# Edges counted for each 16 targets in the prelude, node degrees taken from the work items on GpSimd

### Which function is being tuned?

```python
edge_index = jnp.stack([src, dst])
x = _layernorm(x + _L0_gnn_ref(x, edge_index, W, b))       # GCN: below
x = _layernorm(x + _L1_gnn_ref(x, src, dst, ...))          # attention over edges, gated skip
x = _layernorm(x + _L2_gnn_ref(x, edge_index, ...))        # attention over heads
x = _layernorm(x + _L3_gnn_ref(x, ..., edge_index))        # mean of neighbours, two products
# _L0_gnn_ref, with self loops added to src and dst:
deg = jax.ops.segment_sum(jnp.ones_like(dst), dst, N)
dinv = jax.lax.rsqrt(deg)
agg = jax.ops.segment_sum((x @ W)[src] * (dinv[src] * dinv[dst])[:, None], dst, N)
return jax.nn.relu(agg + b)
```

### Which lines change?

The prelude counts edges by window of 16 targets (8 windows in each of 26 tiles): 26 matmuls of a 128x128 table of windows, 16 columns of edges at a time, against 416 columns of the tile table, written out at the third and fourth pair; VectorE picks the blocks that belong together and adds them. The layout takes its prefix sums from these. Node degrees are counted from the gathered items, on GpSimd: for each of the 16 places of a window a comparison and a sum by halving over the 128 edges of an item; five matmuls behind the build add the items up by node. Root, reciprocal and scaling of the projected rows stand behind the build too. The projection on TensorE is written out and no longer a loop.

```diff
@@ -264,12 +264,25 @@
-        win_d = within(aux, 0, [IP, IC, P])
+        win_d = within(acc[1], 1664, [IP, IC, P])
+        lane8_i = within(acc[1], 6512, [P, 2], I32)
+        lane8 = within(acc[1], 6514, [P, 2])
+        same_row = within(acc[1], 6516, [P, P // WIN * 2])
+        win_sums = within(acc[1], 6540, [P, NT])
+        own_rows = within(aux, 512, [P, P // WIN * 2, NT])
+        win_hot = mask[:].rearrange("p s g d -> p (s g d)").bitcast(BF16)[:, 0:NW * (P // WIN)]
+        span_i = within(acc[1], 2304, [IP, 2, IC], I32)
+        span_parts = within(acc[1], 2314, [IP, 2, IC])
+        same_cell = within(ring, 960, [IP, 2, IC, P])
+        item_deg = within(acc[1], 2324, [IP, WIN, IC])
+        item_win = within(acc[1], 2404, [IP, IC, P // WIN])
+        item_tile = within(acc[1], 2444, [IP, IC, NT])
+        item_node = within(acc[1], 2574, [IP, IC, P // WIN, WIN])
         win_ok = within(aux, 3584, [IP, IC, P])
...
@@ -660,6 +676,29 @@
+            pool.wait_ge(item_parts, 2)
+            steps = 0
+
+            def then(ins):
+                nonlocal steps
+                steps += 1
+                ins.then_inc(cells_same, 1)
+                pool.wait_ge(cells_same, steps)
+
+            for d in range(0, WIN, 2):
+                for n in range(2):
+                    ins = pool.tensor_scalar(same_cell[:, n, :, :], win_d, float(d + n), None, ALU.is_equal)
+                then(ins)
+                half = P // 2
+                while half > 1:
+                    then(pool.tensor_tensor(same_cell[:, :, :, 0:half], same_cell[:, :, :, 0:half],
+                                            same_cell[:, :, :, half:2 * half], ALU.add))
+                    half //= 2
+                then(pool.tensor_tensor(item_deg[:, d:d + 2, :], same_cell[:, :, :, 0], same_cell[:, :, :, 1], ALU.add))
+            for g in range(IC):
+                shape3 = [IP, P // WIN, WIN]
+                pool.tensor_tensor(item_node[:, g, :, :], item_deg[:, :, g].unsqueeze(1).to_broadcast(shape3),
+                                   item_win[:, g, :].unsqueeze(2).to_broadcast(shape3), ALU.mult).then_inc(deg_ready, 1)
@@ -746,14 +785,6 @@
-            act.wait_ge(deg_ready, 1)
-            nc.scalar.activation(dsq[:], deg[:], ACT.Sqrt, bias=ones[:, 0:1]).then_inc(deg_rooted, 1)
-            act.wait_ge(dinv_ready, 1)
-            act.wait_ge(evacuated, 2 + NT)
-
-            for t in range(HALF, NT):
-                nc.scalar.mul(acc[0][:, t, 0:D], acc[0][:, t, 0:D], dinv[:, t:t + 1]).then_inc(y0_ready, 1)
-
@@ -769,6 +800,12 @@
+            act.wait_ge(deg_full, 1)
+            nc.scalar.activation(dsq[:], ps[:, 2, 0:NT], ACT.Sqrt, bias=ones[:, 0:1]).then_inc(deg_rooted, 1)
+            act.wait_ge(dinv_ready, 1)
+            act.wait_ge(evacuated, 2 + NT)
+            for t in range(HALF, NT):
+                nc.scalar.mul(acc[0][:, t, 0:D], acc[0][:, t, 0:D], dinv[:, t:t + 1]).then_inc(y0_ready, 1)
@@ -881,8 +918,6 @@
-            pe.matmul(ps[:, 7, 0:NT], zero_b, zero_b[:, 0:NT], start=True, stop=False, skip_group_check=True)
...
@@ -914,34 +949,53 @@
-            def counts(first, last):
-                def step(p):
-                    for group in range(first, last + 1):
-                        count(p, group)
-                return step
-
-            pipeline(pe, [(0, turn(XW)), (0, counts(0, 1)), (-1, product(XW, w_sb, 0, D)), (0, counts(2, 3))])
-            pe.matmul(ps[:, 7, 0:NT], zero_b, zero_b[:, 0:NT], start=False, stop=True,
-                      skip_group_check=True).then_inc(deg_full, 1)
-
-            pe.wait_ge(deg_ready, 1)
-            pe.matmul(ps[:, 6, 0:NT], ones[:], deg[:], start=True, stop=True)
-            pe.wait_ge(below_ready, 1)
-            for n in range(P // WIN - 1):
-                mm = pe.matmul(ps[:, 5, n * NT:(n + 1) * NT], below[:, n, :], deg[:], start=True, stop=True)
-            mm.then_inc(cum_ready, 1)
-
-            pe.wait_ge(falls_ready, 1)
-            pe.matmul(ps[:, 6, NT:NT + 1], ones[0:ROWS // 4, :], falls_of[0:ROWS // 4, :], start=True,
-                      stop=True).then_inc(cum_ready, 1)
+            def count_windows(half):
+
+                rows = 2 * P // WIN
+                pe.wait_ge(wins_hot, half + 2)
+                for g in range(half * NW // rows // 2, (half + 1) * NW // rows // 2):
+                    mm = pe.matmul(ps[:, 7, 0:rows * NT], win_hot[:, g * P:(g + 1) * P],
+                                   in_tile[:, g * rows:(g + 1) * rows, :].rearrange("p a b -> p (a b)"),
+                                   start=g == 0, stop=g == NW // rows - 1)
+                mm.then_inc(wins_counted, 1)
+
+            def add_windows():
+                pe.wait_ge(sums_ready, 1)
+                pe.matmul(ps[:, 6, 0:NT], ones[:], win_sums, start=True, stop=True)
+                for n in range(P // WIN - 1):
+                    mm = pe.matmul(ps[:, 5, n * NT:(n + 1) * NT], below[:, n, :], win_sums, start=True, stop=True)
+                mm.then_inc(cum_ready, 1)
+                pe.wait_ge(falls_ready, 1)
+                pe.matmul(ps[:, 6, NT:NT + 1], ones[0:ROWS // 4, :], falls_of[0:ROWS // 4, :], start=True,
+                          stop=True).then_inc(cum_ready, 1)
+
+            turn_x, product_x = turn(XW), product(XW, w_sb, 0, D)
+            for i in range(NPAIR + 1):
+                if i < NPAIR:
+                    turn_x(i)
+                if i == 2:
+                    count_windows(0)
+                if i == 3:
+                    count_windows(1)
+                if i == 4:
+                    add_windows()
+                if i >= 1:
+                    product_x(i - 1)
...
@@ -1021,6 +1075,11 @@
+            for g in range(IC):
+                mm = pe.matmul(ps[:, 2, 0:NT], item_node[:, g, :, :].rearrange("p n d -> p (n d)"), item_tile[:, g, :],
+                               start=g == 0, stop=g == IC - 1)
+            mm.then_inc(deg_full, 1)
             pe.wait_ge(y0_first, 1)
@@ -1175,30 +1234,28 @@
...
-            v.tensor_single_scalar(dst_parts_i[:, 0, :], dst_i, P - 1, ALU.bitwise_and)
+            v.tensor_single_scalar(lane8_i[:, 0:1], lane_of[:, 0:1], P // WIN - 1, ALU.bitwise_and)
+            link(v.tensor_single_scalar(lane8_i[:, 1:2], lane_of[:, 0:1], 3, ALU.arith_shift_right))
+            link(v.tensor_copy(lane8, lane8_i))
+            rows, shape_w, shape_t = 2 * P // WIN, [P, NW, P // WIN], [P, NW // 2, NT]
+            link(v.tensor_single_scalar(dst_parts_i[:, 0, :], dst_i, 4, ALU.arith_shift_right))
+            link(v.tensor_single_scalar(dst_parts_i[:, 0, :], dst_parts_i[:, 0, :], P // WIN - 1, ALU.bitwise_and))
             link(v.tensor_single_scalar(dst_parts_i[:, 1, :], dst_i, 7, ALU.arith_shift_right))
             link(v.tensor_copy(dst_parts, dst_parts_i))
-            link(v.tensor_tensor(in_tile, dst_parts[:, 1, :].unsqueeze(2).to_broadcast([P, NW, NT]),
-                                 iota_d[:, 0:NT].unsqueeze(1).to_broadcast([P, NW, NT]), ALU.is_equal))
+            v.tensor_tensor(win_hot.rearrange("p (j n) -> p j n", n=P // WIN),
+                            dst_parts[:, 0, :].unsqueeze(2).to_broadcast(shape_w),
+                            iota_d[:, 0:P // WIN].unsqueeze(1).to_broadcast(shape_w), ALU.is_equal).then_inc(wins_hot, 1)
+            for half in range(2):
+                part = slice(half * NW // 2, (half + 1) * NW // 2)
+                v.tensor_tensor(in_tile[:, part, :], dst_parts[:, 1, part].unsqueeze(2).to_broadcast(shape_t),
+                                iota_d[:, 0:NT].unsqueeze(1).to_broadcast(shape_t), ALU.is_equal).then_inc(wins_hot, 1)
             for n in range(P // WIN - 1):
-                ins = v.tensor_scalar(below[:, n, :], lane_p[:, 0:1].to_broadcast([P, P]), float((n + 1) * WIN), None,
-                                      ALU.is_lt)
-            ins.then_inc(below_ready, 1)
-            v.sem_inc(counted, 4)
-            with v.Fori(0, NPAIR) as i:
-                for group in range(4):
-                    v.wait_ge(counted, i * 4 + (group + 1))
-                    make_places(v, i, group).then_inc(place_ready, 1)
-            v.wait_ge(deg_full, 1)
-            link(v.tensor_copy(deg[:], ps[:, 7, 0:NT]))
-            v.sem_inc(deg_ready, 1)
-            v.wait_ge(deg_rooted, 1)
-            v.reciprocal(dinv[:], dsq[:]).then_inc(dinv_ready, 1)
-            v.wait_ge(dinv_ready, 1)
-            v.wait_ge(evacuated, 2 + NT)
-
-            v.tensor_tensor(acc[0][:, 0:HALF, 0:D], acc[0][:, 0:HALF, 0:D],
-                            dinv[:, 0:HALF].unsqueeze(2).to_broadcast([P, HALF, D]), ALU.mult).then_inc(y0_first, 1)
+                v.tensor_scalar(below[:, n, :], lane8[:, 0:1].to_broadcast([P, P]), float(n + 1), None, ALU.is_lt)
+            link(v.tensor_scalar(same_row, iota_d[:, 0:rows], lane8[:, 1:2], None, ALU.is_equal))
+            v.wait_ge(wins_counted, 2)
```

(54 more changed lines are left out.)

### What does the profiler show before the change?

The page is one execution under the profiler, slowest core; times in us unless marked ns, Lnnn a source line. Parts: engine busy times, 40 slices in busy tenths (PEclk is TensorE's granted clock), DMA queues, the critical chain, the costliest instruction groups (busy, mean ns, idle before and its releaser), DMA issues.

```text
span 2083.5 us, 26623 instructions
## 1 busy us (share of the span) xinstructions
PE 1524.3 (73%) x6327; PEld 1097.2 (53%) x6327; DVE 1307.7 (63%) x3141; ACT 798.5 (38%) x2714; POOL 540.7 (26%) x582
## 2 busy tenths in 40 slices
PE   5844655667999999868778777788702505899998
PEld 3632222225777777635556555556401304788887
DVE  7566888886444434358999999999777407311111
ACT  1222556552011101105677776677737505300000
POOL 0010000000000000057777777777103372100000
PEclk8566677679999999967999999989956857999999
DMA  4001333333566766568787777877340220698894
GB/s 161 0 14 42 134 151 126 158 126 126 214 238 249 270 240 233 187 201 252 246 240 234 241 237 241 238 232 236 119 130 11 65 54 6 127 181 163 162 170 79
DMA packets 201572, 340.19 MB, mean 163 GB/s; under 512 B 33489, under 2 KB 137179, under 8 KB 195291
## 3 DMA queue, kind: packets, MB, share of 16 engines
q1 hardware_dynamic: 165739, 225.23, 36.3%
q0 software_dynamic: 35712, 113.55, 18.1%
HBM read 236.31 MB, written 99.66 MB: 161 GB/s over the span
## 4 chain that ended last, share of the span: by engine, by line
PE 48%; DVE 27%; issue 15%; ACT 4%; DVEq 3%; POOL 1%; DMA 1%; ACTq 1%; SPq 0%; POOLq 0%
PE ps L1144 13%; PE ps L1036 12%; DVE maskT L1392 6%; PE ps L1072 5%; DVE acc L1566 4%; DVE mask L1380 3%; PE ps L1083 3%; PE ps L1015 2%; PE ps L998 2%; PE ps L1019 2%; DVE pairs L1542 2%; ACT arena L829 2%; DVE maskT L1521 1%; PE ps L912 1%; POOL arena L679 1%
## 5 line engine op out<-in xcount | busy, mean ns | idle before, releaser
L679 POOL DMA_INDIRECT arena<-vq_table,srcT x416 | 420.9, 1012 | 165.7 <-issue 98.6
L829 ACT ACTIVATE arena<-arena 128x64 f32<-128x64 f32 x1664 | 398.5, 334 | 0.4
L1072 PE MATMUL ps<-aux,maskT 128*128 x832 | 253.6, 434 | 54.1 <-DVE maskT L1521 47.7
L1083 PE MATMUL ps<-arena,mask 128*128 128x260 f32 x832 | 254.4, 421 | 30.5 <-DVE acc L1566 18.5
L1144 PE MATMUL ps<-acc,arena 128*128 128x257 f32 x1250 | 271.1, 380 | 0.5 <-DVEq L1777 0.5
L998 PE MATMUL ps<-maskT,mask 128*128 128x400 bf16 x600 | 176.7, 434 | 118.2 <-DVE maskT L1392 90.8
L1036 PE MATMUL ps<-acc,arena 128*128 128x256 f32 x1150 | 259.7, 379 | 0.0
L1144 PEld LDWEIGHTS ps<-acc,arena 128*128 128x128 f32 x1250 | 237.4, 190 | 34.2 <-DVEq L1777 0.9
L1036 PEld LDWEIGHTS ps<-acc,arena 128*128 128x128 f32 x1150 | 216.7, 190 | 48.6 <-issue 22.5
L1072 PEld LDWEIGHTS ps<-aux,maskT 128*128 128x128 f32 x832 | 169.0, 214 | 120.1 <-issue 96.8
L1083 PEld LDWEIGHTS ps<-arena,mask 128*128 128x128 f32 x832 | 158.4, 204 | 86.9 <-ACT arena L829 44.5
(11 more groups left out here) (331 smaller groups left out, 1941.0 us busy)
## 6 DMA issues: line engine op xcount, KB each, us to landing
arena<-counts SPq DMA_DIRECT2D x96, 400.0 KB, 7.2
counts_t<-aux SPq DMA_DIRECT2D x23, 1600.0 KB, 5.2
arena<-counts_t SPq DMA_DIRECT2D x23, 1600.0 KB, 7.4
pairs<-dst_rows SPq DMA_DIRECT2D x104, 256.0 KB, 4.7
counts<-mask SPq DMA_DIRECT2D x50, 400.0 KB, 5.1
counts<-maskT SPq DMA_DIRECT2D x25, 400.0 KB, 5.3
counts<-pairs SPq DMA_DIRECT2D x25, 400.0 KB, 5.4
vq_table<-arena SPq DMA_DIRECT2D x26, 256.0 KB, 2.0
```

What stands on the lines that cost most here:

```text
L679: pool.indirect_dma_start(out=slots[:, i % SLOTS, :], out_offset=None, in_=vq_table, in_offset=bass.IndirectOffsetOnAxis(ap=srcT[:, i:i + ...
L829: ins = nc.scalar.mul(rows, rows, slots[:, i % SLOTS, D + h:D + h + 1])
L1072: mm = pe.matmul(ps[:, q % 3, n * D:(n + 1) * D], maskT[:, s % 2 * QUAD + q % 2 * 2 + n, :], aux[:, bass.ds(tiles[q % 4 * 2 + n], 1), :].r ...
L1083: pe.matmul(ps[:, 3 + i % 3, 0:D + H], mask[:, i // GRP % 2, i % GRP, :], slots[:, i % SLOTS, 0:D + H], start=True, stop=True).then_inc(v_ ...
```

### How fast was the old version?

| what | value |
|---|---|
| median of 3 runs | 2091.45 us (2087.73 to 2092.34) |
| profiled execution | 2085.04 us, span 2083.5 us |
| mean granted TensorE clock | 0.855 of full speed |
| 0 to 126.8 us (projection and counting) | PE 91.5 us busy, VectorE 77.6, ScalarE 27.9, clock 0.73 |
| 126.8 to 185.7 us (layout of the items) | PE 15.9 us busy, VectorE 41.9, GpSimd 9.1, clock 0.55 |
| 185.7 to 481.6 us (build) | PE 176.7 us busy, VectorE 242.5, ScalarE 174.0, GpSimd 0.0, clock 0.74 |
| 481.6 to 1000 us | PE 468.5 us busy, VectorE 259.9, clock 0.93 |
| first and last product of the projection | 19.2 us, and its last tile is out at 124.8 us |

### What did the forecast say?

The prediction took the prelude ahead of the build as the span to cut, fixed by TensorE's projection and VectorE's layout. It summed 2091.5 - 54 + 8.5 + 3 and stated 2048 us, range 2030 to 2068.

### Did it help?

Change in run time: -2.8%.

The changed kernel takes 2031.16 us (median of 4 runs, 2030.76 to 2033.89) against 2089.59 us of the kernel before on the same chip: ratio 0.9723, 95% interval 0.9706 to 0.974, or 54 to 61 us less. The profiled executions have spans of 2029.5 and 2083.5 us.

A forecast was written before the change was run, and what follows sets the result against it.

The forecast's parts named there:

- counting paced the projection through TensorE: Prelude: TensorE paces the projection of x, count matmuls included; replacing 416 by 26 wide ones was to gain 28 us.
- 3.8 to 6.1 us: Projection: predicted time for a pair of tiles, from low and high clock product times, transposes and ScalarE's 1.5 us turn-round.
- its end of 97 us: Projection: 13 pairs of tiles from 19.2 us were to end at about 97 us and not 124.8.
- the 36.1 us: Projection: TensorE time taken by the 416 small count matmuls; the 26 wide ones were to cost 9 us.
- the layout of the work items would run inside the projection: Prelude, VectorE: with window sums ready early, the layout from 126.8 to 153.0 runs beside the projection, gaining another 26 us.
- the steps between layout and build stay: Prelude: the steps behind the layout, from 153.0 to the build at 185.7 us, were to remain.
- the square root and the scaling of the projected rows behind the build: After the build: ScalarE's 13 tiles, five matmuls, the root and its table load were to add 8.5 us.
- GpSimd's counting hides behind the build: Build: GpSimd's node counts were to last about 45 us, hidden behind a build of 294 us.
- its price of 3 us: Build: allowance of 3 us for GpSimd's node counts slowing VectorE.
- The rival that the forecast named: Build: GpSimd and VectorE exclude each other, adding 45 us; low clock adds 13; time near 2103; slower given 0.04.
- the likeliest case: Whole kernel: the expected time of 2048 us.

### Why was the prediction right?

The main cause of the 58 us gained is the projection of x at the head of the kernel: it ends at 80.7 us and not at 124.8, because TensorE's granted clock there rose from a mean of 0.68 to 0.97 of full speed (high level, 2.4 GHz, for almost all of it). What had held it mostly at the low level was a loop in which 32 narrow count matmuls a round took a column whose address was computed from the loop's register. Putting such matmuls, and only them, into a loop of the changed kernel cost about 40 us by the ratios (2070.18 us; the projection then ended at 111.8 us); with their address fixed the same loop cost 4 us (2035.35), and the loop without them nothing (2031.94). The other way round, writing out the projection of the old kernel with all its counting kept gained 41 us by itself (2046.0 us), and its projection ended at 81.3 us. So most of this change's gain came with a side of it that its title doesn't name and the forecast doesn't price: that the counts left the loop.

- That counting paced the projection through TensorE was right, but not by the work that the forecast named. It expected the projection to end at about 97 us; it ended at 80.7. For a pair of tiles it gave 3.8 to 6.1 us, by the clock, and its end of 97 us takes some 5.3; measured, a pair takes 3.89 us, the low end, from the sixth pair on (the turn-round of ScalarE that it put at 1.5 us is a wait of 1.42). As what the count costs it named the 36.1 us for which the 416 matmuls kept TensorE busy; their real price was that they were issued slowly, 2.07 to 2.54 us for a burst of 16 against 0.55 with a fixed address, and left the products behind them at 1.06 us for two instead of 0.59. With 416 fixed-address matmuls added to the changed kernel, the products behind them stayed at 0.59 us and the kernel took only 11 us more (2041.32).
- That the layout of the work items would run inside the projection and take 26 us off the path was right: 27.4 us by the two profiles. With the prefix sums put behind the projection, so that the layout ran alone, the kernel took 2052.25 us, 21 us more by the ratios. This is what the smaller count itself brought, since it is done while the projection still runs; the projection's own gain came without it, as the old kernel written out shows.
- That the steps between layout and build stay was right: 33.8 us against 32.7.
- That the square root and the scaling of the projected rows behind the build cost 8.5 us was right: 7.4 us, of which ScalarE's 13 tiles are 5.30.
- That GpSimd's counting hides behind the build was right, but its price of 3 us was too small: beside the kernel before, 12 us in the build and 1 ahead of it. Its operations last 80 us and not 45, and while they run, VectorE's 128x400 comparisons take 541 ns instead of 319 and pace the build. With GpSimd's counting left out (degrees constant) the kernel took 2016.77 us, 14 less by the ratios, the build and the steps ahead of it 11 less, and the comparisons 320 ns. The rival that the forecast named, GpSimd and VectorE holding each other up, is thus real, at 11 to 14 us and not 45. The Trainium skill's GPSIMD Engine Reference, section Key points, says that GpSimd shares its SBUF interfaces with VectorE and contends with VectorE instructions that run in a two-port mode or have two SBUF inputs. The trace agrees in part: the comparisons of 16-bit cells grew by two thirds (in which mode they run, it doesn't show), and two of the float operations with two inputs of 640 elements ahead of the build took 1.22 us where they had taken 0.83. But a third took 0.82 as before, and the wide table builds, also with two inputs, 1247 ns and 1218.

The forecast's own terms come to 2049 us and not the 2048 that it states, and those of its rival to 2104 and not 2103. Summed by the two profiles: 44.1 + 27.4 gained, 1.1 + 12.0 + 7.4 given back, 51.0 us at the first neighbour sums; the forecast had 54 - 8.5 - 3, or 42.5. The terms missed in opposite directions, by 17.5 us on the gain (71.5 for 54) and by 9 on what was given back (20.5 for 11.5), which leaves 8.5 of the 17 us by which the time came out below the likeliest case, just above the lower end of the range (2030 us). That it stayed inside is in part luck: with only the forecast 11.5 us given back, it would have been about 9 us lower and out of the range, by an estimate from these sums. Of the 7 us between 51 and the medians' 58, 3 arise behind the first sums (the profiled spans differ by 54.0), and over 4 because the profiled execution of the kernel before, 2085.04 us, is that much faster than its median; no run here traces either.

### What carries over to other kernels?

Before a stretch is called bound by an engine's work, compare bursts of the same instruction that are issued in different places: here 16 equal matmuls took 0.63 us where they could queue and 2.07 us where they were issued as they came, and that gap, with the low clock behind it, was what the projection paid for, not the work. A matmul in a loop should take its operands at fixed addresses, or be written out, when it is short; and the low clock that follows is charged to its neighbours. Elementwise work that is moved to GpSimd under a stage that VectorE paces is not free: price it by what it does to VectorE's instructions, not by GpSimd's own idle time.

### What did the runs show of the hardware?

- A 128x26 bf16 matmul in a loop took 0.12 to 0.16 us with an address computed from the loop's register (bursts of 16 in 1.86 to 2.54 us) and 0.035 us with a fixed one (0.55 us). The difference seems to lie in its issue, since the same matmuls with computed addresses take 0.04 us each behind longer products (16 in 0.63 us), where they can queue up.
- A trace's busy time didn't tell TensorE's clock: in the looped kernel before it shows as busy 7.1 of 8.2 us a pair and was granted 0.56 to 0.79 of full speed on the mean, while in the written-out form it was busy 21.1 of 28 us, less of its time, and granted 1.00. The Trainium skill, page TensorE: Matmul & The Clock Gate, section Loop structure matters more than you think, says that whether matmuls stay warm is determined by the loop nest and shows a wait for DMA as the bad case. Here no DMA wait stands in the projection, from 33 to 120 us; the address of one operand in the loop decided between a granted clock of 0.66 and 1.00 (from 50 to 78 us).
- GpSimd's comparison of 640 float elements took 1.93 us on average, 3.0 ns an element, about twice the 1.6 ns of its copy. VectorE's work is not what made it long: two of them from 104.5 us took 4.27 us, and from 106.9 us VectorE was idle.
